# Feed forward with its down products one tile behind and all nine products as three single passes of halves; local attention with both turned halves copied by VectorE

## The chip, the cores and the metric

One Trainium2 chip, one core. The metric is the device time of one execution of the kernel, in microseconds (us). The engines are PE (TensorE), DVE (VectorE), ACT (ScalarE), POOL (GpSimd) and SP (SyncE, which issues the transfers here).

## The reference, cut to what matters

The kernel computes two blocks on x of shape (4, 1024, 128). The change touches only the last part, a transformer of two layers on 4096 tokens of width 128. Each layer does:

```python
h = shift_token(x)
q, k, v = split(h @ wqkv)              # 8 heads of 64, each q and k normalised and rotated
o = local_attention(q, k, v)           # windows of 64 queries against 128 keys, softmax
x = x + o @ wo
h = shift_token(x)
h = (h - mu) / sqrt(var + 1e-05) * lg + lb
h = h @ w1 + b1                        # 128 -> 2 * 341
a, g = split(h)
h = a * gelu(g)
x = x + h @ w2 + b2                    # 341 -> 128
```

## The kernel before, in words

Features lie on the 128 partitions and tokens along the free axis. The kernel is a row of phases; each is a block in which every engine has its own instruction list, and between phases all engines meet. The phases around the change run twice, once per layer: `shifted_copy`, an empty block in which SP waits for tables or weights (`wait_for`), `local_attention` (L1441), `shifted_copy`, `wait_for`, `feed_forward` (L1963).

`local_attention` takes four batches (NB) one after the other. A batch first projects q, k and v, and then has a head stage of 16 steps H (NH2): step H handles one half (`hf = H % 2`, four of eight heads) of 128 queries, so two steps make a pair, and there are eight pairs in a batch. The chain of one step goes over five engines. PE makes the scores (L1608); DVE adds the mask and takes the maximum of each of four blocks (`maximum`, L1863) and forms the bias (`bias`, L1872); ACT does four exponentials (`exponential`, L1755); DVE takes reciprocals of the sums in two halves (`inverse_sum`, L1880); POOL scales the probabilities in two halves (`divide`, L1950); PE turns them (`turn`, L1626) into PSUM bank 4 for even H and bank 5 for odd H; somebody copies the turned 128x512 tile to SBUF (`evacuate`); PE multiplies it with the values (`values`, L1644). Every second step ACT also copies an output tile (`leave_out`, L1770). Before the change ACT copies the turned tile of even H (L1765) and DVE that of odd H (L1886).

The order of each engine is written out by hand. PE at step H: scores(H+2), turn(H), values(H-1). ACT at step H: the four exponentials of H+1, then evacuate(H) if H is even. DVE at step H: four maxima and the bias of H+2, two reciprocals of H+1, then evacuate(H) if H is odd; in four even steps of the first three batches a piece of the next batch's split into halves (`split`).

`feed_forward` takes eight tiles of 512 tokens. Per tile PE does a centring product (`centre`, L2007), a variance product (`variance`, L2012), three pairs of up products (`up`, L2018, 128, 128 and 85 columns wide) and three down products (`down`, L2027), all in plain float32. ACT squares the centred tile (L2058), computes rstd by Ln and Exp (L2064, L2067) and does three Gelus (L2074); Ln/Exp and Gelu need different tables, so ACT loads a table twice per tile (L2061 and L2074). DVE normalises (L2096, L2099), forms the gated product hm (L2107) and adds the result to y (L2111). POOL does nothing. `centre` runs three tiles ahead, `variance` and the normalising two. The up results have two slots in PSUM, so an up pair waits for the hm of the pair two before. The first four tiles run in a loop of two tiles per turn (`Fori`, in `steps`), the last four are written out.

`product` (L78) is the kernel's way of making a float32 product from three passes in the type fp32r: high half times high half, and the two mixed ones. It is used elsewhere (the mixture-of-experts phase, tiles `mo_`, and the attention's projections); `upper` (L68) makes a high half with a cast, `lower` (L73) the low half with a subtraction.

## Time and profile before

| what | us |
|---|---|
| median of 3 runs | 2365.08 (2364.44 to 2366.29) |
| the profiled execution, its own time | 2369.75 |
| its span in the trace | 2368.0 |
| PE busy | 2027.0 (86%) |
| DVE busy | 1597.8 (67%) |
| ACT busy | 1333.3 (56%) |
| POOL busy | 895.2 (38%) |
| mean granted TensorE clock | 0.937 of full |

Busy shares are means over phases that have different limits, so the table does not say what bounds a single phase. In the rows of a timeline the columns are start in us, duration in us, engine, line, operation, output and inputs with shapes, count, and in brackets the idle time before and who ended it.

### The profile page before, as it was taken

How to read it: one execution, taken by the hardware profiler on the slowest of the kernel's cores; microseconds unless marked ns; L12 is line 12 of the kernel's file. 1: busy time of each engine (PE TensorE's matmuls, PEld its weight loads, DVE VectorE, ACT ScalarE, POOL GpSimd, SP SyncE). 2: the span in 40 equal slices, each digit the busy share in tenths (PEclk: the TensorE clock that was granted, in tenths of full speed). 3: DMA queues.
4: the chain of work that ended last, by engine and by line, in shares of the span. 5: the costliest groups of instructions: out<-in, count | busy, mean ns of one | idle time of the engine just before them, and what ended most of it. 6: DMA issues, size and time to landing. Idle time of an engine off the chain costs nothing. (4 is left out here: it accounts for less than half of the span.)

```text
span 2368.0 us, 41533 instructions
## 1 busy us (share of the span) xinstructions
PE 2027.0 (86%) x13932; PEld 1233.9 (52%) x13932; DVE 1597.8 (67%) x4189; ACT 1333.3 (56%) x2732; POOL 895.2 (38%) x808
## 2 busy tenths in 40 slices
PE   6958888877999998669999958988987788899877
PEld 3313333345777775347777635555552265566532
DVE  3639999947888886668888547557553465665634
ACT  4944344434666665224444348577675476867854
POOL 0359889920000001534444415435440054544500
PEclk9969999978999999879999979999998899999999
DMA  1023233212121111541220030100100011011000
GB/s 63 3 75 107 107 107 106 71 72 74 37 72 37 37 37 68 178 116 30 55 58 26 3 109 2 34 20 17 34 2 27 10 34 35 2 34 35 2 0 36
DMA packets 43184, 116.66 MB, mean 49 GB/s; under 512 B 4584, under 2 KB 13568, under 8 KB 40512
## 3 DMA queue, kind: packets, MB, share of 16 engines
q1 hardware_dynamic: 42976, 114.03, 16.0%
q8 instruction: 112, 1.84, 0.3%
q14 instruction: 96, 0.79, 0.1%
HBM read 82.69 MB, written 16.12 MB: 42 GB/s over the span
## 5 line engine op out<-in xcount | busy, mean ns | idle before, releaser
L524 POOL TENSOR_TENSOR ms_inp<-a_w,ms_Bb 128x1024 f32<-128x1024 f32 x128 | 296.1, 2354 | 30.4 <-DVE ms_st L552 19.6
L552 DVE TENSOR_TENSOR_SCAN ms_st<-ms_ring,ms_inp 128x1024 f32<-128x1024 f32 x128 | 286.6, 2279 | 21.1 <-POOL ms_inp L524 11.5
L588 PE MATMUL ms_p_y<-ms_st,k_consts 128*128 128x512 f32 x512 | 252.8, 619 | 51.4 <-DVE ms_st L552 51.4
L1755 ACT ACTIVATE at_sqq<-at_sqk,at_nb,at_rnq 128x128 f32<-128x128 f32 x512 | 246.4, 493 | 5.3 <-DVE at_nb L1872 5.3
L816 ACT ACTIVATE mo_hid<-mo_p_up,b_gw 128x512 f32<-128x512 f32 x256 | 169.6, 692 | 131.6 <-PE mo_p_up L82 130.9
L1831 DVE SCALAR_TENSOR_TENSOR at_oT<-at_bank,d_dv,d_tables 128x512 f32<-128x512 f32 x256 | 180.6, 747 | 85.8 <-ACT at_sqq L1715 42.7
L509 ACT ACTIVATE ms_ring<-a_delta 128x1024 f32<-128x1024 f32 x128 | 131.5, 1028 | 187.8 <-DVE ms_st L552 177.0
L1950 POOL TENSOR_TENSOR at_sqq<-at_sqq,at_rs 128x256 f32<-128x256 f32 x256 | 164.3, 651 | 165.5 <-DVE at_rs L1880 163.6
L1300 ACT ACTIVATE ba_pT<-ba_p_t 128x512 f32<-128x512 f32 x240 | 133.0, 596 | 163.6 <-PE ba_p_t L1184 161.7
L1151 POOL TENSOR_SCALAR_AFFINE_SELECT ba_pT<-ba_pT 128x512 f32<-128x512 f32 x224 | 138.8, 637 | 170.1 <-ACT ba_pT L1300 168.8
L588 PEld LDWEIGHTS ms_p_y<-ms_st,k_consts 128*128 128x128 f32 x512 | 89.0, 191 | 214.4 <-DVE ms_st L552 143.8
L75 DVE TENSOR_TENSOR mo_hid_lo<-mo_hid,mo_hid_hi 128x512 fp32r<-128x512 f32 x256 | 173.5, 691 | 14.8 <-ACT mo_hid_hi L820 9.7
L1945 POOL TENSOR_TENSOR at_q<-at_oT 128x512 f32<-128x512 f32 x64 | 101.9, 1592 | 204.6 <-DVE at_oT L1831 203.5
L1318 DVE CUSTOM_DVE_ANT_0 ba_dump<-ba_p_s,c_cm,ba_gmin 128x256 f32<-128x256 f32 x384 | 162.5, 478 | 23.0 <-PE ba_p_s L1166 20.5
L1626 PE MATMUL at_bank<-k_consts,at_sqq 128*128 128x128 f32 x512 | 115.6, 320 | 50.1 <-POOL at_sqq L1950 45.7
L2274 POOL MEMSET c_kst<- 128x1024 f32 x8 | 7.3, 951 | 391.7 <-SPq L188 391.7
L82 PE MATMUL at_bank<-at_sh_hi,d_qk_w_hi 128*128 128x512 f32 x256 | 125.0, 488 | 17.4 <-DVE at_oT L1831 17.4
L1166 PE MATMUL ba_p_s<-c_kst,c_qx 128*128 128x256 f32 (+1 forms) x512 | 120.3, 323 | 21.0 <-DVE ba_mask_r L70 15.5
L1863 DVE CUSTOM_DVE_ANT_0 at_sqk<-at_bank,d_masks 128x128 f32<-128x128 f32 x512 | 117.9, 287 | 30.0 <-PE at_bank L1608 29.9
L1166 PEld LDWEIGHTS ba_p_s<-c_kst,c_qx 128*128 128x128 f32 x512 | 87.3, 200 | 57.6 <-DVE ba_nmx L1318 22.8
L1626 PEld LDWEIGHTS at_bank<-k_consts,at_sqq 128*128 128x128 f32 x512 | 57.6, 153 | 101.5 <-issue 52.7
L82 PE MATMUL mo_p_up<-mo_h_hi,b_w_hi 128*128 128x512 f32 x256 | 102.5, 401 | 5.5 <-DVE mo_h_lo L75 5.5
(249 smaller groups left out, 4915.6 us busy)
## 6 DMA issues: line engine op xcount, KB each, us to landing
ms_Bb<-B_scratch SPq DMA_DIRECT2D x16, 2048.0 KB
mo_wb<-w_scratch SPq DMA_DIRECT2D x8, 2048.0 KB
at_v_mid<-at_v SPq DMA_DIRECT2D x24, 512.0 KB, 4.4
qk_scratch<-rq_hi SPq DMA_DIRECT2D x32, 256.0 KB, 4.5
c_kst<-qk_scratch SPq DMA_DIRECT2D x16, 416.0 KB
c_qx<-qk_scratch SPq DMA_DIRECT2D x64, 104.0 KB
bw_w_full<-in_W SPq DMA_DIRECT2D x2, 2048.0 KB
qk_scratch<-rq_lo SPq DMA_DIRECT2D x16, 256.0 KB, 4.4
```

What stands on the lines that cost most here:

```text
L75: return engine.tensor_tensor(lo.bitcast(F32R), full, hi, ALU.subtract)
L82: last = nc.tensor.matmul(out, w[i].bitcast(F32R), x[j].bitcast(F32R), start=start and n == 0, stop=stop and n == 2)
L524: nc.gpsimd.tensor_tensor(inp[:, at % NI, :], w[:, c, b * L:(b + 1) * L], Bb[:, q % 2, i, :], ALU.mult).then_inc(inp_done, 1)
L552: nc.vector.tensor_tensor_scan(st[:, at % NT, :], ring[place(b, k) % ND][:, :], inp[:, at % NI, :], 0.0, ALU.mult, ALU.add).then_inc(st_do ...
L588: last = nc.tensor.matmul(p_y[:, c, a, :], ident, st[:, at % NT, a * TILE:(a + 1) * TILE], start=False, stop=n == NS - 1)
L816: nc.scalar.activation(hid[:, i, :], p_up[:, i, :], ACT.Gelu_apprx_tanh, bias=bias).then_inc(gelu_done, 1)
L1166: last = nc.tensor.matmul(p_s[:, e, G % 2 * W2:G % 2 * W2 + k1 - k0], qx[:, slot, 4 * G + s, c0:c0 + QT].bitcast(F32R), kst[:, g // NI8 % ...
L1318: nc.vector.tensor_tensor_reduce(dump[:, u % 2, 0:width], p_s[:, G // 2, G % 2 * W2:G % 2 * W2 + width], mask_s[:, 1 if g % NI8 == 1 else ...
L1626: return nc.tensor.transpose(to[:, c * QT:(c + 1) * QT], block, ident)
L1755: nc.scalar.activation(pr[:, H % RP, c, :], ms[:, H % 2, c, :], ACT.Exp, bias=nb[:, H % 2, c:c + 1], scale=rnq[:, i, 4 * hf + c:4 * hf + c ...
L1831: last = nc.vector.scalar_tensor_tensor(out=turned[:, u % 2, a, :], in0=bank[2 * a + u % 2][:, :], scalar=W["scales"][:, 2 * z + a:2 * z + ...
L1950: nc.gpsimd.tensor_tensor(part, part, rs[:, H % 2, 2 * p:2 * p + 2].unsqueeze(2).to_broadcast([P, 2, QT]), ALU.mult).then_inc(pn_done, 1)
```

## The change

In `feed_forward` every up and down product becomes a `product` of halves. DVE makes the high and low half of the normalised tile (`fh`) and the high half of `hm`; POOL makes the low half of `hm`; the weights' halves are made at the start of the phase (high on DVE, low on POOL), from weights padded to 352 columns per side. The down products of tile t now stand among the up products of tile t+1, and adding to y moves with them. The `Fori` loop is gone, all eight tiles are written out. The empty `wait_for` block before `feed_forward` is gone, DVE waits for the weights itself. In `local_attention` `evacuate` leaves ACT's list and DVE does it for every H.

```diff
 local_attention
@@ scalar
-                def evacuate(H):
-                    act.wait_ge(t_done, H + 1)
-                    ...
-                    nc.scalar.activation(prT[:, 0, :], bank[4][:, :], ACT.Copy).then_inc(ev_done[0], 1)
-                        if H % 2 == 0:
-                            evacuate(H)
@@ vector
                 def evacuate(H):
+                    hf = H % 2
                     dve.wait_ge(t_done, H + 1)
                     if H % NH2 >= 2:
                         dve.wait_ge(av_done, H - 1)
-                    nc.vector.tensor_copy(prT[:, 1, :], bank[5][:, :]).then_inc(ev_done[1], 1)
+                    else:
+                        dve.wait_ge(qt_mm, 2 * (H // NH2) + 2)
+                    nc.vector.tensor_copy(prT[:, hf, :], bank[4 + hf][:, :]).then_inc(ev_done[hf], 1)
-                        if H % 2 == 1:
-                            evacuate(H)
-                        elif b + 1 < NB and 6 <= H - h0 < 14:
+                        evacuate(H)
+                        if H % 2 == 0 and b + 1 < NB and 6 <= H - h0 < 14:
                             split(b + 1, (H - h0 - 6) // 4, (H - h0 - 6) // 2 % 2)
 feed_forward
@@ tensor
-                    for a in range(2):
-                        last = nc.tensor.matmul(p_u[0:HW[r], 2 * n + a, :],
-                                                W["w1"][:, a * HID + r * P:a * HID + r * P + HW[r]], fh[:, j, :],
-                                                start=True, stop=True)
+                    for a in range(2):
+                        c0 = a * HIDP + r * P
+                        last = product(nc, p_u[0:HW[r], 2 * (u % 2) + a, :], [w[:, c0:c0 + HW[r]] for w in w1],
+                                       (fh_hi[:, t % 2, :], fh_lo[:, t % 2, :]), True, True)
                 def down(t, r):
-                    pe.wait_ge(hm_done, 3 * t + r + 3)
+                    pe.wait_ge(hlo_done, 3 * t + r + 1)
...
+                for t in range(NT + 1):
+                    if t < NT:
+                        pe.wait_ge(flo_done, t + 1)
+                    for r in range(3):
+                        if t < NT:
+                            up(t, r)
+                        if t > 0:
+                            down(t - 1, r)
+                    if t + 2 < NT:
+                        variance(t + 2)
+                    if t + 3 < NT:
+                        centre(t + 3)
@@ vector
+                    upper(nc.vector, fh_hi[:, t % 2, :], fh[:, :]).then_inc(fhi_done, 1)
+                    dve.wait_ge(fhi_done, t + 1)
+                    lower(nc.vector, fh_lo[:, t % 2, :], fh[:, :], fh_hi[:, t % 2, :]).then_inc(flo_done, 1)
...
+                    upper(nc.vector, hm_hi[0:HW[r], t % 2, r, :], hm[0:HW[r], r, :]).then_inc(hhi_done, 1)
...
+                for t in range(NT):
+                    for r in range(3):
+                        gated(t, r)
+                    if t > 0:
+                        leave_down(t - 1)
+                    if t + 2 < NT:
+                        normalise(t + 2)
+                leave_down(NT - 1)
@@ gpsimd
+                lower(nc.gpsimd, w1[1][:, :], W["w1"][:, :], w1[0][:, :]).then_inc(wlo_done, 1)
+                lower(nc.gpsimd, w2[1][:, :, :], W["w2"][:, :, :], w2[0][:, :, :]).then_inc(wlo_done, 1)
+                for t in range(NT):
+                    for r in range(3):
+                        u = 3 * t + r
+                        pool.wait_ge(hhi_done, u + 1)
...
+                        lower(nc.gpsimd, hm_lo[0:HW[r], t % 2, r, :], hm[0:HW[r], r, :], hm_hi[0:HW[r], t % 2, r, :]
+                              ).then_inc(hlo_done, 1)
 build
-                wait_for(nc, ff_loaded[n], 32)
```

## Rows read from the trace of the kernel before

**Rows 1.** Windows, head stage: length, busy PE, PEld, DVE, ACT, POOL, clock, DMA, GB/s.

```profile
1460.30:1489.10 28.80, 24.01 (x433) 16.79 (x432) 20.16 (x135) 28.76 (x109) 16.55 (x25) 0.99 0.01 3
```

**Rows 2.** Timeline of ACT, one pair of the head stage.

```profile
1470.43 0.49 ACT L1755 ACTIVATE at_sqq<-at_sqk,at_nb,at_rnq 128x128 f32<-128x128 f32 x1
...
1472.83 0.48 ACT L1755 ACTIVATE at_sqq<-at_sqk,at_nb,at_rnq 128x128 f32<-128x128 f32 x1
...
1474.74 0.58 ACT L1765 ACTIVATE at_qn<-at_bank 128x512 f32<-128x512 f32 x1
1475.22 0.49 ACT L1755 ACTIVATE at_sqq<-at_sqk,at_nb,at_rnq 128x128 f32<-128x128 f32 x1
```

**Rows 3.** Timeline of DVE, the same pair.

```profile
1473.04 0.69 DVE L1886 COPY at_qn<-at_bank 128x512 f32<-128x512 f32 x1
1473.78 0.29 DVE L1863 CUSTOM_DVE_ANT_0 at_sqk<-at_bank,d_masks 128x128 f32<-128x128 f32 x1
...
1474.74 0.16 DVE L1872 SCALAR_TENSOR_TENSOR at_nb<-at_mx,at_rnq 128x4 f32<-128x4 f32 x1
```

**Rows 4.** Timeline of PE, the even step's turn in the same pair.

```profile
1473.64 0.67 PE L1626 MATMUL at_bank<-k_consts,at_sqq 128*128 128x128 f32 x4
```

**Rows 5.** Instructions on the turned tile: durations min/median/max in ns, first and last start.

```profile
L1886 DVE COPY at_qn<-at_bank x64: 669/687/693, 1457.8 to 2252.4; 128x512 f32<-128x512 f32 x64
```

**Rows 6.** Timeline of feed forward, tiles in the loop.

```profile
1808.16 1.28 ACT L2074 ACT_TABLE_LOAD   x1 [1.23 <-PE ff_p_u L2018]
...
1817.40 0.75 DVE L2111 SCALAR_TENSOR_TENSOR d_y<-ff_p_d,d_dv,d_y 128x512 f32 x1 [2.00 <-PE ff_p_d L2027]
...
1828.40 0.75 DVE L2111 SCALAR_TENSOR_TENSOR d_y<-ff_p_d,d_dv,d_y 128x512 f32 x1 [2.01 <-PE ff_p_d L2027]
```

**Rows 7.** Timeline of feed forward, a written-out tile: PE, ACT, DVE.

```profile
1845.19 1.02 PE L2027 MATMUL ff_p_d<-ff_hm,d_w_w 128*128 128x512 f32 x2
...
1846.05 1.02 PE L2012 MATMUL ff_p_v<-ff_sq,k_consts 128*128 128x512 f32 x2
...
1845.39 0.68 ACT L2074 ACTIVATE ff_gg<-ff_p_u,d_dv 85x512 f32<-85x512 f32 x1 [2.07 <-PE ff_p_u L2018]
...
1848.11 0.63 ACT L2067 ACTIVATE ff_rstd<-ff_lnv 128x512 f32<-128x512 f32 x1
...
1849.24 1.28 ACT L2074 ACT_TABLE_LOAD   x1
...
1850.55 0.69 ACT L2074 ACTIVATE ff_gg<-ff_p_u,d_dv 128x512 f32<-128x512 f32 x1
...
1851.27 0.75 DVE L2107 SCALAR_TENSOR_TENSOR ff_hm<-ff_p_u,d_dv,ff_gg 128x512 f32<-128x512 f32 x1 [0.51 <-ACT ff_gg L2074]
...
1852.07 1.12 PE L2027 MATMUL ff_p_d<-ff_hm,d_w_w 128*128 128x512 f32 x2
```

**Rows 8.** Timeline of PE in the mixture-of-experts phase, two single passes one after the other.

```profile
563.16 0.40 PE L82 MATMUL mo_p_dn<-mo_hid_lo,b_w_hi 128*128 128x512 f32 x1
563.39 0.40 PE L82 MATMUL mo_p_dn<-mo_hid_hi,b_w_lo 128*128 128x512 f32 x1
```

**Rows 9.** Groups of DVE in the mixture-of-experts phase: count, busy us, mean ns.

```profile
L75 DVE TENSOR_TENSOR mo_hid_lo<-mo_hid,mo_hid_hi 128x512 fp32r<-128x512 f32 x256 | 173.5, 691 | 14.8 <-ACT mo_hid_hi L820 9.7
...
L70 DVE CAST mo_hid_hi<-mo_hid 128x512 fp32r<-128x512 f32 x128 | 54.1, 423 | 2.6 <-ACT mo_hid L816 2.5
```

**Rows 10.** Timeline, POOL and DVE where both work on SBUF alone.

```profile
1447.46 1.29 POOL L1945 TENSOR_TENSOR at_oT<-at_oT 128x512 f32<-128x512 f32 x1 [0.45 <-DVE at_oT L1831]
1448.01 1.28 DVE L1845 SCALAR_TENSOR_TENSOR at_k<-at_rn,at_oT 128x512 f32<-128x512 f32 x1 [0.63 <-ACT at_rn L1727]
...
1877.61 2.11 POOL L75 TENSOR_TENSOR d_qk_w_lo<-dw_qk_full,d_qk_w_hi 128x640 fp32r<-128x640 f32 x1 [110.65 <-DVE d_qk_w_hi L70]
```

**Rows 11.** Timeline, start and end of the first feed forward phase.

```profile
1795.30 0.60 ACT L2058 ACTIVATE ff_sq<-ff_p_c 128x512 f32<-128x512 f32 x1 [0.36 <-PE ff_p_c L2007]
...
1875.51 0.75 DVE L2111 SCALAR_TENSOR_TENSOR d_y<-ff_p_d,d_dv,d_y 128x512 f32<-128x512 f32 x1 [1.22 <-PE ff_p_d L2027]
```

More of the change, by code:

```diff
@@ L1414 @@
 HR = HID - 2 * P
+HIDP = 352
 LN_SCALE = 65536.0
@@ L1506, in local_attention @@
         t_done = m.sem("t_done")
-        ev_done = [m.sem("ev_act"), m.sem("ev_dve")]
+        ev_done = [m.sem(f"ev_done{n}") for n in range(2)]
         av_done = m.sem("av_done")
@@ L1960, in _, with feed_forward @@
                         divide(H, 1)
-def feed_forward(nc, tag, W, y, sh, center, mean, eps_col):
+def feed_forward(nc, tag, W, loaded, n_loads, y, sh, center, mean, eps_col):
     NT = T // TILE
@@ L1992, in feed_forward @@
         y_done = m.sem("y_done")
-        def steps(eng, step):
-            with eng.Fori(0, NT // 2 - 2) as p:
-                step(2 * p, 0, 3)
-                step(2 * p + 1, 1, 3)
-            for t in range(NT - 4, NT):
-                step(t, t % 2, NT - 1 - t)
+        fhi_done = m.sem("fhi_done")
+        flo_done = m.sem("flo_done")
+        hhi_done = m.sem("hhi_done")
+        hlo_done = m.sem("hlo_done")
+        whi_done = m.sem("whi_done")
+        wlo_done = m.sem("wlo_done")
         with nc.Block() as block:
@@ L2004, in _, with centre @@
             def _(pe):
[L2005 to L2016 removed]
+                def centre(t):
+                    if t >= 2:
+                        pe.wait_ge(xn_done, t - 1)
+                    nc.tensor.matmul(p_c[:, t % 2, :], center, sh[:, cols(t)], start=True, stop=True).then_inc(cen_mm, 1)
@@ L2043, in _ @@
-                nc.tensor.sem_inc(var_mm, 2)
-                nc.tensor.sem_inc(up_mm, 4)
-                nc.tensor.sem_inc(down_mm, 3)
-                centre(0, 0)
-                centre(1, 1)
-                variance(0, 0)
-                variance(1, 1)
-                centre(2, 0)
-                steps(nc.tensor, step)
+                    pe.wait_ge(hlo_done, 3 * t + r + 1)
+                    if r == 0 and t > 0:
+                        pe.wait_ge(y_done, t)
+                    product(nc, p_d[:, :], [w[0:HW[r], r, :] for w in w2],
+                            (hm_hi[0:HW[r], t % 2, r, :], hm_lo[0:HW[r], t % 2, r, :]), r == 0, r == 2).then_inc(down_mm, 1)
@@ new lines, in _ @@
+                centre(0)
+                centre(1)
+                variance(0)
+                variance(1)
+                centre(2)
+                pe.wait_ge(wlo_done, 2)
+                for t in range(NT + 1):
[10 more added lines that the diff above has]
+                        centre(t + 3)
@@ L2069, in step @@
-                def step(t, j, ahead):
-                    for r in range(3):
-                        n = (3 * j + r) % 2
-                        act.wait_ge(up_mm, 3 * t + r + 5)
-                        act.wait_ge(hm_done, 3 * t + r + 1)
-                        nc.scalar.activation(gg[0:HW[r], n, :], p_u[0:HW[r], 2 * n + 1, :], ACT.Gelu,
-                                             bias=W["b1"][0:HW[r], 3 + r:4 + r]).then_inc(gelu_done, 1)
-                    if ahead >= 2:
-                        inverse_deviation(t + 2, j)
-                    if ahead >= 3:
-                        square(t + 3, 1 - j)
@@ L2081, in _ @@
-                nc.scalar.sem_inc(sq_done, 2)
-                nc.scalar.sem_inc(ln_done, 1)
-                nc.scalar.sem_inc(rstd_done, 2)
-                square(0, 0)
-                square(1, 1)
-                inverse_deviation(0, 0)
-                inverse_deviation(1, 1)
-                square(2, 0)
-                steps(nc.scalar, step)
+                    if t >= 2:
+                        act.wait_ge(var_mm, t - 1)
+                    nc.scalar.activation(sq[:, t % 2, :], p_c[:, t % 2, :], ACT.Square).then_inc(sq_done, 1)
@@ new lines, in inverse_deviation @@
+                def inverse_deviation(t):
+                    nc.scalar.preload_act_table_set(LN_EXP)
+                    act.wait_ge(var_mm, t + 1)
+                    if t >= 1:
+                        act.wait_ge(rstd_done, t)
+                    nc.scalar.activation(lnv[:, :], p_v[:, :], ACT.Ln, bias=eps_col).then_inc(ln_done, 1)
+                    act.wait_ge(ln_done, t + 1)
+                    if t >= 2:
+                        act.wait_ge(xn_done, t - 1)
+                    nc.scalar.activation(rstd[:, t % 2, :], lnv[:, :], ACT.Exp, scale=-0.5).then_inc(rstd_done, 1)
@@ new lines, in _ @@
+                square(0)
+                square(1)
+                inverse_deviation(0)
+                inverse_deviation(1)
+                square(2)
+                for t in range(NT):
+                    for r in range(3):
+                        u = 3 * t + r
+                        act.wait_ge(up_mm, u + 1)
+                        if u >= 2:
+                            act.wait_ge(hm_done, u - 1)
+                        nc.scalar.activation(gg[0:HW[r], u % 2, :], p_u[0:HW[r], 2 * (u % 2) + 1, :], ACT.Gelu,
+                                             bias=W["b1"][0:HW[r], 3 + r:4 + r]).then_inc(gelu_done, 1)
+                    if t + 2 < NT:
+                        inverse_deviation(t + 2)
+                    if t + 3 < NT:
+                        square(t + 3)
```

128 lines of the change are left out of this document (59 added, 69 removed).

## The prediction

> **What bounds the kernel now.** I read the page's engine shares first: PE is busy 86% of the span, but that is a mean over phases, so it names no limit for the two phases that change. The next view is the windows by stage, the one after it the timeline of a single period in each stage; what a period costs, and which wait ends last in it, is read there.
>
> Head stage of local attention. Over 28.80 us ACT is busy 28.76, DVE 20.16, PE 24.01 and POOL 16.55 [rows 1]: ACT sets the pace, and the reader should look at its timeline alone. It issues one exponential every 0.48 us or so. An even step runs from 1470.43 to 1472.83, which is 2.40 (four exponentials and `leave_out`), an odd one from 1472.83 to 1474.74, which is 1.91, and then comes the copy of the even step's turned tile, which takes 0.48 of ACT's queue (1474.74 to 1475.22) [rows 2]. A pair is 4.79 us.
>
> Feed forward. Tiles in the loop take 1828.40 - 1817.40 = 11.00 us from one addition to y to the next [rows 6]. A plain product takes PE 0.86 (1846.05 - 1845.19) [rows 7], eleven of them 9.4 us, so PE is not the only limit. The rest is the Gelu table load: in the loop ACT sits idle for 1.23 us until PE's first up pair is there and only then loads the table for 1.28 [rows 6]. In the written-out tiles the same load stands ahead of the wait (1849.24, no idle time, and the Gelu follows it at 1850.55) [rows 7].
>
> **Attention, part by part.** 64 copies leave ACT and join 64 that DVE already does [rows 5] (the even steps are as many as the odd ones). ACT's own pair becomes 4.79 - 0.48 = 4.31. DVE has 28.80 - 20.16 = 8.64 us free in six pairs, 1.4 per pair, and is asked for one copy of 0.69 more, so the work fits; the question is where it stands in the chain. From the end of an even step's exponentials (1472.83) DVE does a reciprocal, the copy at 1473.04, the four maxima from 1473.78 and the bias at 1474.74 [rows 3]; the bias takes 0.16 and some 0.03 pass until ACT starts, so the exponentials of the second next step can start 1474.93 - 1472.83 = 2.10 after that end. Before, this was hidden for the even steps: ACT was still copying until 1475.22. For the odd steps there was no DVE copy in the chain at all. After it, every step has a copy in it. From one even step's start to the next: 2.40 + 2.10 = 4.50, against ACT's 4.31; for odd steps 1.91 + 2.10 = 4.01, hidden. If the copy were followed at once by the maxima (some of the 0.74 between them is slack; the copy lasts 0.69), 2.10 would be nearer 2.02 and the pair 4.42. So a pair gains 0.29 to 0.37, bounded above by 0.48 (ACT alone sets the pace) and below by nothing.
>
> The new wait on DVE is for the turn of even steps. Behind it in DVE's queue stand, in some steps, a piece of `split`, then the maxima of H+3, for which ACT waits. The turn of the even step starts at 1473.64 and lasts 0.67, until 1474.31 [rows 4], and DVE would come to it 0.2 after the odd step's exponentials, at 1474.96: 0.65 to spare, more with a shorter period only if PE keeps up; PE has 28.80 - 24.01 = 4.8 us free in six pairs, 0.8 per pair [rows 1], and the pair shrinks by 0.3. The pieces of `split` (0.42 and 0.69, the cast and the subtraction of [rows 9]) come before odd steps' maxima, where 4.50 - 4.01 = 0.49 of cover stands; only the longer one sticks out, 0.1 or 0.2, four times per layer's three batches at most, under 1.5 us in all.
>
> Per batch there are eight pairs. The first has no `leave_out` and at a clock still granted at half PE sets its pace, the last has no maxima behind it; I count six gains of 0.29 to 0.37, 1.7 to 2.2 us. PE's and ACT's work after the stage waits for its last step, so it is carried to the end. Eight batches (four, two layers): 14 to 18, I take **15 us**. Bounds: 0, and 8 batches x 7.5 x 0.48 = 29.
>
> **Feed forward, part by part.** Durations: a single pass of 512 columns is issued every 563.39 - 563.16 = 0.23 us [rows 8], so a product of halves takes 0.70 and a plain one 0.86. PE per tile: 9 x 0.70 + 2 x 0.86 = 8.0, against 9.4. DVE per tile: before 3 x 0.75 + 0.75 + 0.69 + 0.55 = 4.2; added 4 casts of 0.42 and a subtraction of 0.69 [rows 9], 6.6. POOL: three subtractions. The nearest rows are 1.29 for 512 columns and 2.11 for 640 of fp32r [rows 10], scaled 1.69; 3.9 to 5.1 per tile.
>
> The period is set by neither engine alone but by a chain, which I read from a written-out tile [rows 7]. Let the third up pair of tile t end at 0 (1845.19, where the down product starts). The Gelu starts at 0.20, then come a table load, Ln, Exp (1848.11), the square, the second table load (1849.24) and the first Gelu of tile t+1 at 5.36; hm starts at 6.08, and PE gets the slot at 6.88. The third up pair is two products of halves, 2 x 0.70 = 1.40: **8.28**. PE's own list until that pair is 3 down, 4 up, variance and centre: 7 x 0.70 + 2 x 0.86 = 6.6, so it waits 0.3 and the chain rules. DVE: rstd is ready at 1848.74, that is 3.55, and normalising with its halves takes 0.72 + 0.59 + 0.46 + 0.65 = 2.4 (starts, each with its wait), until 6.0; hm can start at 6.08, so it is hidden by less than 0.1. The down products are one tile behind, so POOL's low halves have some 4 us of cover; without the delay that 1.3 to 1.7 plus cast would stand in the chain. The table load stands ahead of its wait in all eight tiles.
>
> The phase: as before `sq` of tile 2 starts at 1795.30 [rows 11]; the table is loaded by 1797.2, the first Gelu starts then, hm at 1797.9, PE goes on at 1798.7, and the third up pair of tile 0 ends at 1800.1. The weights' halves (704 + 384 columns on POOL at 1.29/512 to 2.11/640 us per column, 2.7 to 3.6, behind 0.9 of casts) start with the phase some 10 us before and are hidden. Then 5 x 8.28, one of 8.2 (no square; DVE's 6.0 rules), one of 6.3 (no normalising, PE alone), to 1856.0. The tail: Gelu, hm, cast, POOL's 1.29, down 0.70 and y: 0.2 + 0.7 + 0.75 + 0.5 + 1.35 + 0.95 + 0.75 = 5.2, to 1861.2. Before, y's last addition ended at 1876.26 [rows 11]. Gain 15.1; the second phase has the same rows and starts at full clock, where DVE's extra 1.1 for the halves is not hidden at first: 14.4. Together **29.5 us**. The empty block: no row has it alone; the gaps between phases without and with one differ by 0.2 to 0.5, I take 0.4, twice, **0.8**; bounds 0 and 1.5.
>
> The Trainium skill ("SBUF — State Buffer", section "SBUF: two separate sides") says that VectorE and GpSimd hold a shared port pair exclusively for a whole instruction, and that the other one blocks. The trace agrees: DVE's instruction with two SBUF inputs, issued at 1448.01 while POOL works until 1448.75, is shown with 1.28 [rows 10], where one of that kind and size takes 0.69 [rows 9]. In the new feed forward POOL always works beside such instructions of DVE.
>
> By the rows: with POOL at 1.29 its three subtractions end at about 3.9 in the frame above, while DVE's own SBUF-only work of normalising begins at 4.3, so only hm's casts are held up, and they have cover. This is in the sum as nothing.
>
> **The sum.** 15 + 29.5 + 0.8 = 45.3 us. Against the profiled execution's 2369.75 (its span is 2368.0) that gives 2324.5; the median is 4.67 lower, so 2365.08 - 45.3 = **2320 us**.
>
> **Rivals.**
> - Attention gives nothing (A): DVE's chain is so much longer, by an idle quarter of a microsecond here and there, that the pair stays at 4.79. It needs 2.40 instead of 2.10 for the chain. For it: DVE's margin is thin, and DVE would be some 90% busy (20.16 + 6 x 0.69 in 27 us). Against: the 2.10 is measured with the copy in it. Time: 2365 - 30.3 = 2335.
> - The port (B): POOL needs 1.69 per subtraction. Then its three end at 4.7, normalising (its SBUF-only part from 4.3) ends at 6.4 or later instead of 6.0, hm is late and each of 12 tiles takes 0.35 longer, 4.2 us; if normalising is also held up by a whole further subtraction of 1.29, 1.2 more in each of 12 tiles, 15 us. The first gives 2324, the second 2335. The skill's rule of the exclusive pair, named above, is this one; the mechanism is one tile's normalising waiting for the one before's low halves.
> - ACT alone (C): the chain hides DVE, the pair is 4.31; 8 x 6.5 x 0.48 = 25 instead of 15: 2310.
> - Feed forward gains only by leaving the loop (D), because single passes behind plain products don't come at 0.23: period 8.8 to 9.1 as in the last plain tiles: 16 x 0.6 = 10 us less: 2330.
> - Slower (E): DVE in the head stage comes to the even step's turn before PE is done with it. Each such wait lands in the chain of the next maxima. To eat the 30.3 us of feed forward too, 48 pairs must each be 0.63 over 4.79, so the chain 3.03 and not 2.10, with the turn 0.93 + 0.65 = 1.6 us later against DVE than it is. Time beyond 2370.
>
> **How the numbers follow.** The forecast (2314 to 2326) 0.50; A 0.12; B 0.13; C 0.10; D 0.10; E 0.05. The range reaches from C's 2309 to A and B's 2337 and leaves out E, the far parts of B and D together with A. No change to the other side than E is seen; within 0.2% (4.7 us, about what a measurement of this kernel can tell from no change) would take A, B and D together: 0.03. Faster 0.92, slower 0.05.
>
> **What would show it.** Head stage: no L1765 rows, 128 copies on L1886 of 0.69, even steps' starts 4.4 to 4.5 apart (E: DVE idle before the copy, ended by PE L1626; C: 4.3). Feed forward: y's additions 8.3 apart, PE busy near 97% there; single passes 0.23 apart; no idle time ahead of a table load that PE ends; POOL's subtraction 1.3 (B: 1.7, or DVE's L75 shown at over 1 us); the phase 75 us from its first product to the last addition, instead of 91. Wrong would be, above all, a period over 8.7, which one late engine in a chain with margins under 0.1 to 0.3 can bring about, or a head stage not shorter than before.

## The result: faster, by somewhat less than forecast

The changed kernel takes 2328.86 us (median of 4 runs, 2326.73 to 2330.07), the kernel before 2365.68 on the same chip: ratio 0.9843, 95% interval 0.9827 to 0.9858, or 37 us less (34 to 41). The forecast was 45.3 less and 2320, with a range from 2309 to 2337.

Between the two profiled executions the span fell from 2368.0 to 2327.2, that is 40.8. Not all of it is the change's. The rows below are the last one of the shifted copy ahead of the first attention phase, from the timelines of VectorE (before, then after): 4.5 us were gone by then, in phases that are the same in both.

```profile
1399.17 0.06 DVE L1437 MEMSET d_sh<- 64x1 f32 x1
```

```profile
1394.65 0.06 DVE L1438 MEMSET d_sh<- 64x1 f32 x1
```

So the comparison goes by stages of the traces. The first column sums the eight head stages, each from the start of its first exponential to that of its last; the second sums both feed forward phases, from the start of the first square to the end of the last addition to y.

| kernel | head stages, us | feed forward, us |
|---|---|---|
| before | 296.3 | 176.5 |
| changed | 284.0 | 153.3 |
| forecast for it | 281.3 | 147.0 |

The change is worth 12.3 and 23.2. The gap in which the empty block stood, from the last copy of ScalarE to the first square, is 5.25 and 2.77 instead of 6.00 and 3.60, so 0.75 and 0.83 shorter, 1.58: together 37.1.

**Head stage.** The windows view has five pairs of a batch with pieces of `split` and five of the last batch of the layer, which has none (columns as in [rows 1]).

```profile
1458.05:1480.73 22.68, 19.64 (x352) 13.32 (x352) 20.57 (x124) 22.11 (x87) 13.43 (x20) 1.00 0.01 3
1731.18:1753.12 21.94, 20.49 (x362) 13.68 (x360) 19.00 (x120) 21.90 (x87) 12.21 (x21) 1.00 0.01 3
```

The second is 4.39 us per pair with ScalarE busy 21.90 of 21.94, as in [rows 1] but with one copy less per pair. Its own pair would be 4.31; the rest is a wait that the busy time hides, at the end of every odd step. One odd step of that batch, from its first exponential to that of the next step (timeline, all engines):

```profile
1744.32 0.67 PE L1609 MATMUL at_bank<-at_k,at_q 64*64 64x128 f32 x16
1744.37 0.48 ACT L1756 ACTIVATE at_sqq<-at_sqk,at_nb,at_rnq 128x128 f32<-128x128 f32 x1
...
1744.59 0.69 DVE L1880 COPY at_qn<-at_bank 128x512 f32<-128x512 f32 x1
...
1745.19 0.28 DVE L1854 CUSTOM_DVE_ANT_0 at_sqk<-at_bank,d_masks 128x128 f32<-128x128 f32 x1
...
1745.80 0.48 ACT L1756 ACTIVATE at_sqq<-at_sqk,at_nb,at_rnq 128x128 f32<-128x128 f32 x1
...
1746.15 0.16 DVE L1863 SCALAR_TENSOR_TENSOR at_nb<-at_mx,at_rnq 128x4 f32<-128x4 f32 x1
...
1746.19 0.19 ACT L1756 ACTIVATION_READ_ACCUMULATOR at_sqq<-at_sqk,at_nb,at_rnq 128x1 f32 x1
...
1746.35 0.49 ACT L1756 ACTIVATE at_sqq<-at_sqk,at_nb,at_rnq 128x128 f32<-128x128 f32 x1
```

The step takes 1.98 and not 1.91, as its last interval is 0.55 instead of 0.48: the bias is out at 1746.31, and the read of the accumulator, which otherwise runs under the next exponential, fills the gap (in one odd step of each batch the interval is 0.61). The chain over VectorE gives just this time: the copy starts 0.22 into the step, the maxima 0.60 later, right as the copy ends, the bias 0.96 after them and the exponential 0.20 after that. The scores were through at 1744.99, some 0.2 ahead of the maxima. The first row of the windows is 4.54 per pair, and there ScalarE is idle for 0.57. GpSimd is busy 13.43 for 20 divisions there, and 12.21 for 21 in the second; this turns out to be the point. The copies are what was expected of [rows 5] (instructions on the turned tile: min/median/max ns):

```profile
L1880 DVE COPY at_qn<-at_bank x128: 685/689/693, 1450.6 to 2222.3; 128x512 f32<-128x512 f32 x128
```

**Feed forward.** One period from ScalarE's timeline, to be held against [rows 6] and [rows 7]:

```profile
1821.85 0.68 ACT L2079 ACTIVATE ff_gg<-ff_p_u,d_dv 85x512 f32<-85x512 f32 x1 [1.77 <-PE ff_p_u L82]
1822.56 1.28 ACT L2058 ACT_TABLE_LOAD   x1
1823.85 0.69 ACT L2062 ACTIVATE ff_lnv<-ff_p_v,k_eps_col 128x512 f32<-128x512 f32 x1
1824.57 0.63 ACT L2066 ACTIVATE ff_rstd<-ff_lnv 128x512 f32<-128x512 f32 x1
1825.11 0.58 ACT L2055 ACTIVATE ff_sq<-ff_p_c 128x512 f32<-128x512 f32 x1
1825.71 1.28 ACT L2079 ACT_TABLE_LOAD   x1
1827.00 1.43 ACT L2079 ACTIVATE ff_gg<-ff_p_u,d_dv 128x512 f32<-128x512 f32 x2
1830.21 0.68 ACT L2079 ACTIVATE ff_gg<-ff_p_u,d_dv 85x512 f32<-85x512 f32 x1 [1.77 <-PE ff_p_u L82]
```

From third Gelu to third Gelu 8.36 us, without a gap from the first table load to the second Gelu: the chain that was forecast with 8.28, and no idle time ahead of a table load. The tiles before the last two keep that pace. The end doesn't (timelines of VectorE and TensorE, first phase):

```profile
1840.42 0.74 DVE L2120 SCALAR_TENSOR_TENSOR d_y<-ff_p_d,d_dv,d_y 128x512 f32<-128x512 f32 x1
...
1841.30 0.47 PE L82 MATMUL ff_p_d<-ff_hm_hi,ff_w_hi 128*128 128x512 f32 x1 [0.79 <-DVE d_y L2120]
...
1846.43 0.75 DVE L2110 SCALAR_TENSOR_TENSOR ff_hm<-ff_p_u,d_dv,ff_gg 85x512 f32<-85x512 f32 x1 [0.85 <-ACT ff_gg L2079]
...
1847.55 0.74 DVE L2120 SCALAR_TENSOR_TENSOR d_y<-ff_p_d,d_dv,d_y 128x512 f32<-128x512 f32 x1
...
1848.44 0.47 PE L82 MATMUL ff_p_d<-ff_hm_hi,ff_w_hi 128*128 128x512 f32 x1 [2.06 <-DVE d_y L2120]
...
1850.81 0.75 DVE L2120 SCALAR_TENSOR_TENSOR d_y<-ff_p_d,d_dv,d_y 128x512 f32<-128x512 f32 x1 [2.52 <-PE ff_p_d L82]
```

`p_d` is one bank, so TensorE can't begin the down products of a tile before the tile ahead has been added to y, and in VectorE's order that addition stands behind the third gated product of the next tile. While a period is set by ScalarE this costs nothing. In the last two tiles TensorE waits for it, first 0.79 and then 2.06 us. In the second phase, after the same wait, TensorE's clock was granted at 0.56 of full over the nine last passes (columns as above):

```profile
2311.96:2315.84 3.88, 3.88 (x9) 2.58 (x9) 0.00 (x0) 0.00 (x0) 0.55 (x1) 0.56 0.00 0
1848.44:1850.77 2.33, 2.33 (x9) 1.58 (x9) 0.00 (x0) 0.00 (x0) 0.55 (x1) 1.00 0.00 0
```

Those passes took 3.88 us, and in the first phase, at full clock, 2.33.

### The profile page after: what moved, and what is told of

It reads as the page before. It is cut to its first block and busy times, and to the rows that moved or that the text cites. A ratio compares the mean times of both kernels' runs of the same rounds, so it can differ in the third digit from the quotient of the medians.

```text
span 2327.2 us, 41811 instructions
## 1 busy us (share of the span) xinstructions
PE 1997.4 (86%) x14076; PEld 1257.1 (54%) x14076; DVE 1682.8 (72%) x4337; ACT 1309.3 (56%) x2668; POOL 961.0 (41%) x860
## 5 line engine op out<-in xcount | busy, mean ns | idle before, releaser
L588 PEld LDWEIGHTS ms_p_y<-ms_st,k_consts 128*128 128x128 f32 x512 | 89.4, 191 | 215.6 <-DVE ms_st L552 144.6
L1854 DVE CUSTOM_DVE_ANT_0 at_sqk<-at_bank,d_masks 128x128 f32<-128x128 f32 x512 | 117.8, 286 | 16.6 <-PE at_bank L1609 14.7
```

Source lines behind the costliest of these rows:

```text
L588: last = nc.tensor.matmul(p_y[:, c, a, :], ident, st[:, at % NT, a * TILE:(a + 1) * TILE], start=False, stop=n == NS - 1)
```

## The experiments

All were timed beside the kernel before, by five rounds (three where said). An interval is some 3 us to each side, so whole times tell apart what differs by more than 4 or 5 us; where less is at stake, the stage in the trace decides. Of the head stages' sum some 2 us are no property of a kernel: the second pair of a batch, where the clock rises, took from 4.7 to 6.2. (Pairs are counted from the start of an odd step.) Batches in which it took the same are a finer measure: 35.64 us for one with pieces of `split` in the changed kernel, 34.87 for one without. In the same way, the end of a feed forward phase at TensorE's lower clock adds up to 1.6 us to the last column.

| kernel | median | ratio to before (95%) | head stages | feed forward |
|---|---|---|---|---|
| changed | 2328.9 | 0.9843 (0.9827 to 0.9858) | 284.0 | 153.3 |
| attention alone | 2352.7 | 0.9952 (0.9940 to 0.9965) | 283.0 | |
| feed forward alone | 2342.8 | 0.9907 (0.9891 to 0.9924) | | 154.4 |
| tiles written out | 2356.7 | 0.9967 (0.9954 to 0.9979) | | 166.1 |
| new order, plain products | 2350.1 | 0.9938 (0.9925 to 0.9950) | | 163.3 |
| short pieces of split | 2321.6 | 0.9818 (0.9803 to 0.9833) | 278.3 | |
| copy between reciprocals | 2328.5 | 0.9848 (0.9835 to 0.9862) | 282.8 | |
| short low halves | 2328.2 | 0.9843 (0.9828 to 0.9858) | | 152.6 |
| new tail | 2322.9 | 0.9822 (0.9807 to 0.9837) | | 149.3 |
| shorter chain | 2321.8 | 0.9824 (0.9809 to 0.9839) | | 149.4 |
| pieces in halves | 2326.3 | 0.9838 (0.9825 to 0.9852) | 282.6 | |
| three together | 2317.0 | 0.9802 (0.9788 to 0.9815) | 282.0 | 145.1 |
| pieces moved, with the two of feed forward | 2316.4 | 0.9799 (0.9786 to 0.9812) | 280.1 | 144.6 |

**1. Attention alone.** `local_attention` of the changed kernel in the kernel before.

> The kernel before with the attention half of the change alone (VectorE copies both turned halves). Theory from the profile after: the pair of head steps is 4.4 us instead of 4.79 and the split pieces cost about 0.7 us in each of six batches, so the eight head stages give back 12 us: about 2353.5. The prediction's own step was 15 us (2350). Rival (attention gives nothing, the gain seen after is the feed forward's or the run's own spread): 2363 or more.

Measured 11.4 us less by the ratio (8 to 14), 13 by the head stages, where the theory had 12; nothing of it depends on the feed forward. The rival falls.

**2. Feed forward alone.** The rest of the change, with attention as before.

> The kernel before with the feed forward half alone (down products a tile behind, halves, written out, the empty block gone); attention as before. Theory: the two phases are 11 to 13.8 us shorter by the profiles, 24.8 with the block: about 2341. The prediction's step was 30.3 (2335). The sum with the attention half alone should be the whole gain of 36.8; if the two sums differ from it by over 3 us, the parts act on each other.

22 us less by the ratio (18 to 26), 22.1 by the phases and 1.6 for the block. By the ratios 11.4 + 22 = 33.4, 3.6 less than the whole gain of 37; that is more than the 3 us that the expectation had named, but within the intervals. By the stages 13.3 + 22.1 + 1.6 = 37.0, against 37.1. So no run shows that the halves of the change act on each other. In this run TensorE's clock fell to half in both tails.

**3. The tiles written out.**

```diff
-            with eng.Fori(0, NT // 2 - 2) as p:
-                step(2 * p, 0, 3)
-                step(2 * p + 1, 1, 3)
-            for t in range(NT - 4, NT):
-                step(t, t % 2, NT - 1 - t)
+            for t in range(NT):
+                step(t, t % 2, min(3, NT - 1 - t))
```

> The kernel before with its feed forward tiles all written out instead of four of them in a loop; plain products, the old order, the loads as before. Theory: the Gelu table load then stands ahead of its wait in all tiles, the four loop tiles cost 9.4 us (11 plain products of 0.86) instead of 11.0: 4 x 1.6 x 2 phases = 12.8 us less, 2353. Rival (the loop's price is not the table load but the order of the products): no more than 3 us less, 2362 or more.

The phases are 10.4 us shorter, the whole 7.8 by the ratio (5 to 11): less than the 12.8 expected, as the period is 9.56 and not 9.4, but far from the rival's 3. The table load does what was said; ScalarE's timeline has it right behind the square, with no wait ahead of it, and the Gelu directly after (the kernel before first, with what the late load of [rows 6] cost TensorE; then this kernel):

```profile
1810.98 1.12 PE L2027 MATMUL ff_p_d<-ff_hm,d_w_w 128*128 128x512 f32 x2 [1.20 <-DVE ff_hm L2107]
```

```profile
1802.38 0.58 ACT L2055 ACTIVATE ff_sq<-ff_p_c 128x512 f32<-128x512 f32 x1
1802.98 1.28 ACT L2071 ACT_TABLE_LOAD   x1
1804.28 0.69 ACT L2071 ACTIVATE ff_gg<-ff_p_u,d_dv 128x512 f32<-128x512 f32 x1
```

**4. The new order with plain products.** In the changed feed forward each `product(...)` is again one plain `matmul`, and the casts and subtractions are gone; attention is as in the kernel before.

> The feed forward of the change with its order (down products a tile behind, written out, no empty block) but plain products in place of the halves; attention as before. Theory: PE sets the period, 11 x 0.86 = 9.4 us, so the order gives nothing over the written-out loop and the halves are worth 9.4 - 8.34 = 1.1 in each of some 12 tiles: about 2353 less the block's 1.5, 2351, and 10 to 13 us slower than the feed forward with halves. Rival (the delay itself is what shortens the period, the halves being worth nothing): within 3 us of the feed forward half alone, about 2342.

14.7 us less than before by the ratio (12 to 18). The windows view over three periods shows TensorE busy for the whole stretch, 9.44 each:

```profile
1815.24:1843.57 28.33, 28.33 (x67) 12.09 (x66) 12.42 (x19) 19.27 (x25) 0.00 (x0) 1.00 0.00 1
```

So of the 23 us of feed forward 10.4 come from leaving the loop, 2.8 from the new order, and 9 to 10 from the halves, which take TensorE from 9.44 to under 8.36 per tile. The price of the plain products was forecast too high, though: 7 us in whole times and 9.0 in the phases, not 10 to 13: four periods of a phase are 1.1 apart, 9.44 against 8.35, its start and its last tiles are not. The rival, that the delay alone does it, falls.

**5. Short pieces of split** (three rounds).

```diff
-  upper(nc.vector, sh_hi[:, j, :], sh[:, cols(2 * b + j)])
+  cut = 16 if b > 0 else TILE
+  upper(nc.vector, sh_hi[:, j, 0:cut], sh[:, bass.ds((2 * b + j) * TILE, cut)])
```

and the same for the subtraction.

> The changed kernel with the pieces of split that stand in the head stages of batches 1 to 3 (the cast and the subtraction, 512 columns each) cut to 16 columns; the rest of sh_hi and sh_lo keeps what batch 0 left, so the projections of later batches work on the wrong values. Theory: the split pieces cost what the profile shows between batches with and without them, 0.7 us in each of six batches: all eight head stages take 34.9 us from first to last exponential, instead of 35.6 in six of them, 4.4 us less in all, about 2324.5. The prediction's figure was under 1.5 us in all. Rival (the last batch of a layer is shorter for another reason, such as the clock or what stands behind the stage): the six stay at 35.6.

The head stages fell by 5.7 us, some 4.5 of it beyond the second pairs, and the pairs with a piece from 4.58, 4.73 and 4.56 to 4.38: the pieces are the cause. But not by their length on VectorE. In the changed kernel a step with the subtraction looks like this (timeline, all engines):

```profile
1560.09 1.72 POOL L1943 TENSOR_TENSOR at_sqq<-at_sqq,at_rs 128x256 f32<-128x256 f32 x2 [1.15 <-DVE at_rs L1871]
...
1560.65 0.68 DVE L75 TENSOR_TENSOR at_sh_lo<-d_sh,at_sh_hi 128x512 fp32r<-128x512 f32 x1
...
1561.86 0.44 PE L1627 MATMUL at_bank<-k_consts,at_sqq 128*128 128x128 f32 x2 [0.60 <-POOL at_sqq L1943]
...
1562.23 0.34 PE L1645 MATMUL at_bank<-at_qn,at_v_mid 128*64 128x64 f32 x4
...
1562.84 0.34 PE L1609 MATMUL at_bank<-at_k,at_q 64*64 64x128 f32 x4
...
1563.58 0.29 DVE L1854 CUSTOM_DVE_ANT_0 at_sqk<-at_bank,d_masks 128x128 f32<-128x128 f32 x1 [0.32 <-PE at_bank L1609]
```

and with 16 columns like this:

```profile
1558.68 1.18 POOL L1945 TENSOR_TENSOR at_sqq<-at_sqq,at_rs 128x256 f32<-128x256 f32 x2 [1.11 <-DVE at_rs L1873]
...
1559.31 0.58 DVE L75 TENSOR_TENSOR at_sh_lo<-d_sh,at_sh_hi 128x16 fp32r<-128x16 f32 x1
1559.44 0.92 PE L1627 MATMUL at_bank<-k_consts,at_sqq 128*128 128x128 f32 x4 [0.16 <-POOL at_sqq L1945]
```

In the second, VectorE's 16 columns are shown with 0.58 us, longer than a whole cast of 512 (0.42), and the pair is not longer for it. In the first, VectorE's instruction begins as GpSimd's first division ends, and GpSimd's pair of divisions takes 1.72 instead of 1.18, 0.54 more. The second half of the turn waits for that, then the values, and the scores of the next step behind them in TensorE's queue, on which the next maxima wait for 0.32. A piece costs what it takes from GpSimd. The Trainium skill ("SBUF — State Buffer", section "SBUF: two separate sides") has a shared port pair that GpSimd, or an instruction of VectorE with two SBUF inputs, holds exclusively from start to end; both traces agree for the subtraction, each with the other engine as the one that waits.

**6. The copy between the two reciprocals.**

```diff
                             inverse_sum(H + 1, 0)
-                            inverse_sum(H + 1, 1)
-                        evacuate(H)
+                        evacuate(H)
+                        if H + 1 < h0 + NH2:
+                            inverse_sum(H + 1, 1)
```

> The changed kernel with the copy of turned step H placed between the two reciprocals of step H+1 instead of behind both. Theory: the chain from an even step's last exponentials through reciprocal, copy, four maxima and bias has VectorE idle for 0.34 us before the second reciprocal; with the copy there the chain is 0.34 to 0.69 shorter, and the pair comes down from 4.38 to ScalarE's own 4.31 (eight stages x 7 x 0.07 = 4 us less, 2325, split pieces hidden too then: up to 8 less, 2321). Rival (TensorE isn't done with turning H at that place, as its own chain through GpSimd's division is as long): VectorE waits for the turn before the copy, the second reciprocal and the division behind it come later, and the pair is 4.5 or more: 2333 or more.

No change: 0.9848 against 0.9843, and a pair without a piece is 4.37 as before. With a cast in the way a pair is 4.50 or 4.48, not 4.58 or 4.56. VectorE comes to the maxima earlier, and waits for the scores instead (its timeline in that kernel):

```profile
1735.66 0.29 DVE L1854 CUSTOM_DVE_ANT_0 at_sqk<-at_bank,d_masks 128x128 f32<-128x128 f32 x1 [0.39 <-PE at_bank L1609]
```

The second reciprocal is behind the copy, so the second division, turn, values and scores come later: the rival's chain, at no more than the 4.37 of before. The run moves the copy and that reciprocal at once, so it does not show that the copy cost nothing where it stood; in the changed kernel the maxima start at its end, as shown above. It shows that a second chain, over GpSimd and TensorE, is as long when the copy goes first.

**7. Short low halves** (three rounds).

```diff
-  lower(nc.gpsimd, hm_lo[0:HW[r], t % 2, r, :], hm[0:HW[r], r, :], hm_hi[0:HW[r], t % 2, r, :])
+  lower(nc.gpsimd, hm_lo[0:HW[r], t % 2, r, 0:32], hm[0:HW[r], r, 0:32], hm_hi[0:HW[r], t % 2, r, 0:32])
```

> The changed kernel with GpSimd's three low halves of hm per tile cut from 512 columns to 32, and the pass of the down product that used them reading the high half instead, so the output lacks the low halves' share. Theory: GpSimd's 1.28 us per subtraction holds VectorE's casts up (0.82 to 0.96 instead of 0.43) but under cover, so the period stays 8.34; only the tail, where the last low half stands before the last product, gets up to 1 us shorter: within 2 us of the changed kernel's 2329. Rival (the port is what the feed forward lost against the forecast): VectorE's casts all at 0.43, the period 8.2 or less and the phases 2 us or more shorter each: 2324 or less.

The period stays 8.35, and the whole is 2328.2. The groups of the stretch from 1790 to 1840 us (count, busy us, mean ns) show what was taken away, first in the changed kernel, then here:

```profile
L75 POOL TENSOR_TENSOR ff_hm_lo<-ff_hm,ff_hm_hi 128x512 fp32r<-128x512 f32 (+1 forms) x19 | 24.4, 1286 | 27.2 <-DVE ff_hm_hi L70 27.2
...
L70 DVE CAST ff_hm_hi<-ff_hm 128x512 fp32r<-128x512 f32 (+1 forms) x19 | 11.9, 628 | 0.7
```

```profile
L70 DVE CAST ff_hm_hi<-ff_hm 128x512 fp32r<-128x512 f32 (+1 forms) x19 | 8.1, 426 | 0.6
L75 POOL TENSOR_TENSOR ff_hm_lo<-ff_hm,ff_hm_hi 128x32 fp32r<-128x32 f32 (+1 forms) x18 | 4.5, 252 | 45.4 <-DVE ff_hm_hi L70 45.4
```

GpSimd lengthens VectorE's casts by 0.2 on average, and no period by anything. The same contention costs nothing here and 0.2 to 0.36 us a piece in attention.

**8. A new tail** (three rounds).

```diff
-                    if r == 0 and t > 0:
+                    if r == 0 and 0 < t < NT - 1:
                         pe.wait_ge(y_done, t)
-                    product(nc, p_d[:, :], ...
+                    product(nc, (p_v if t == NT - 1 else p_d)[:, :], ...
```

VectorE reads the same bank, and makes the last low half itself, so the run changes two things.

> The changed kernel with the last tile's down products in the bank of the variance (so that they don't wait for the addition to y of the tile before), and the last of the three low halves of that tile made by VectorE. Theory: this takes away the wait of 2.06 us of TensorE before the last three down products, which are then done but for the last as soon as the other tile's; the last addition starts 1.9 us behind the one before it or less, instead of 3.3, and where TensorE's granted clock fell to half in that wait (4.8 instead of 3.3) that is gone too. 2 to 3.5 us less per phase, 5 in all: about 2324. Rival (the end of the phase is bound by the halves on GpSimd, not by the bank): the last addition starts within 0.5 us of where it does now.

The last addition now starts 1.13 us behind the one before it, not 3.3 or 4.8, in both phases (that one itself comes some 0.7 later than it did), and the clock stays full:

```profile
1846.18 0.74 DVE L2125 SCALAR_TENSOR_TENSOR d_y<-ff_p_d,d_dv,d_y 128x512 f32<-128x512 f32 x1
...
1847.31 0.75 DVE L2125 SCALAR_TENSOR_TENSOR d_y<-ff_p_v,d_dv,d_y 128x512 f32<-128x512 f32 x1 [0.39 <-PE ff_p_v L82]
```

From the sixth addition to the last it is 9.04 us against 10.39 in the first phase and 9.01 against 11.95 in the second, 4.3 together; the phases are 4.0 shorter. The wait of 2.06 us is gone, and no tail of the three kernels with this edit shows the lower clock. The low half on VectorE has a share in it: the last product still waits for that half, 0.46 us, and GpSimd's, at 1.27 instead of 0.69, would have come some 0.6 later (an estimate from these durations). The two were not run apart.

```profile
1845.57 0.69 DVE L75 TENSOR_TENSOR ff_hm_lo<-ff_hm,ff_hm_hi 85x512 fp32r<-85x512 f32 x1
...
1846.31 0.50 PE L82 MATMUL ff_p_v<-ff_hm_hi,ff_w_hi 85*128 85x512 f32 x1 [0.46 <-DVE ff_hm_lo L75]
```

**9. A shorter chain** (three rounds). The square of tile t+3 is issued behind the first Gelu of tile t+1, and the low half of the normalised tile behind the next tile's first gated product.

```diff
+                        if r == 0 and 3 <= t + 2 < NT:
+                            square(t + 2)
                     if t + 2 < NT:
                         inverse_deviation(t + 2)
-                    if t + 3 < NT:
-                        square(t + 3)
```

> The changed kernel with the square of tile t+3 moved from behind the second exponential table's work to behind the next tile's first Gelu, and with the low half of the normalised tile made behind the next tile's first product with the gate instead of ahead of it. Theory: ScalarE's chain sets the period (8.34), the square is 0.58 of it and VectorE's low half would be late by 0.69 next: with both out of it TensorE's own 27 x 0.23 + 2 x 0.86 = 8.0 rules; 5 or 6 periods per phase x 0.34 x 2 = 3.5 to 4 us less, about 2325. Rival (the period is TensorE's already): 8.34 stays.

The period is 7.98. The windows view over four of them, changed kernel first:

```profile
1798.75:1832.15 33.40, 32.81 (x127) 22.31 (x126) 28.32 (x45) 25.74 (x33) 15.42 (x12) 1.00 0.00 0
```

```profile
1795.17:1827.01 31.84, 31.84 (x127) 22.72 (x126) 28.11 (x46) 25.66 (x33) 16.94 (x12) 1.00 0.00 1
```

TensorE is now busy all the time, with the same 127 passes, at the 8.0 that the prediction counted for it. So what set the 8.34 was the chain from which the edit took the square, with ScalarE's rows without a gap in it, as theory and prediction had it, or VectorE's low half close behind it; the two moves were not run apart.

**10. The pieces in halves.** Each piece of `split` in two of 256 columns, one in each even step.

> The changed kernel with each piece of split in the head stages cut in two of 256 columns (0.22 to 0.25 and 0.36 us instead of 0.43 and 0.69), one behind the copy of each of the eight even steps instead of four of 512 columns behind four of them. Theory: a piece costs only what sticks out of the slack of some 0.3 us before an odd step's maxima, 0.2 for a cast and 0.36 for a subtraction now; halves stick out by 0.1 or nothing: 0.4 to 0.7 less in each of six batches, 2.5 to 4.5 in all, 2325. Rival (VectorE's total work is what counts, the pair being bound by its busy time): the same work costs the same, 2329, and the six batches stay at 35.6.

A miss: the stages gained 1.4 us, and of that only 0.12 in each of six batches (35.52 instead of 35.64) is the edit's, the rest stands in second pairs. The halves are not half as long. The subtraction of 256 columns is shown with 0.79, more than that of 512 (0.68), as GpSimd was on the port, and its two pairs are 4.64 and 4.61 (timeline):

```profile
1554.25 1.19 POOL L1945 TENSOR_TENSOR at_sqq<-at_sqq,at_rs 128x256 f32<-128x256 f32 x2 [0.76 <-DVE at_rs L1873]
...
1554.93 0.79 DVE L75 TENSOR_TENSOR at_sh_lo<-d_sh,at_sh_hi 128x256 fp32r<-128x256 f32 x1
```

Eight pieces meet GpSimd where four did. The rival (VectorE's total work counts) doesn't hold either, since the casts in halves, at 0.57 and 0.62, left their pairs at 4.37 and 4.44.

**11. Three together.**

> The changed kernel with the edits of three experiments together: the split pieces in halves, the square and the low half off the chain, and the last tile's down products in the variance's bank with its last low half on VectorE. Theory: the savings lie in different stages or, in the feed forward, in different tiles, so they add: 3.5 for the split, 4 for the periods (7.98 instead of 8.34, as measured), 5 for the tails: 2329 - 12.5 = 2316. Rival (with the period TensorE's own, the tail's saving overlaps with the chain's): 2320.

2317.0, a ratio of 0.9802, whose interval (to 0.9815) lies clear of the changed kernel's (from 0.9827): about 10 us faster than it and 47 than the kernel before. Most of it is the feed forward's. The feed forward phases are 145.1, 8.2 less; the two savings there were 4.0 and 3.9 alone, so they add. The 3.5 for the split, on which the sum of 2316 also counted, did not come (experiment 10): its 2317.0 is right in part by luck.

**12. The pieces moved.** The two feed forward edits, and the pieces whole again in steps 0, 2, 14 and 15.

> The two feed forward edits (tail and chain) together with the split pieces whole again (512 columns), but in other steps: behind the copies of head steps 0 and 2, where TensorE at half clock sets the pace, and of steps 14 and 15, where no maxima follow. Theory: a piece costs what it takes from GpSimd's division of the same moment by holding the port both use, and that only where division, turn, values, scores and maxima set the pace; in steps 0, 2, 14 and 15 they don't, so the six batches come down from 35.5 or 35.6 to 34.9: 6 x 0.65 = 4 us less than the version with the pieces in halves (2317.0): 2313. Rival (the pieces cost their own length on VectorE wherever they stand): no less than 2317.

Half a miss: 2316.4, and the stages are 1.9 us shorter than in the version before, not 4; a batch with pieces takes 35.28 instead of 35.52, not the 34.9 of the theory. The times of the two kernels, 2316.4 and 2317.0, can't be told apart, so it is the stages that speak against the rival. In steps 14 and 15 the pieces cost nothing: the pairs behind the fourth are 4.38 or less, and from a batch's last exponential to the next one's first it is 54.9 us, as in the changed kernel. In step 0 the cast lengthened its pair by 0.23, of which the next pair, where the clock rises, gave 0.18 back; in step 2 the subtraction cost its 0.36, as the clock was full again by then and it met the divisions just as in experiment 5:

```profile
1547.88 1.72 POOL L1943 TENSOR_TENSOR at_sqq<-at_sqq,at_rs 128x256 f32<-128x256 f32 x2 [1.75 <-DVE at_rs L1871]
1548.44 0.68 DVE L75 TENSOR_TENSOR at_sh_lo<-d_sh,at_sh_hi 128x512 fp32r<-128x512 f32 x1
...
1549.65 0.44 PE L1627 MATMUL at_bank<-k_consts,at_sqq 128*128 128x128 f32 x2 [0.60 <-POOL at_sqq L1943]
```

## Why the prediction was right, and where it was not

The sign and the range held, and so did the two mechanisms that carry the gain; two costs were priced too low, and the sum was 8 us too large. By its own steps:

- **ScalarE loses a copy per pair, VectorE has room for it: right.** Where no piece of `split` is in the way, a pair is 4.38, a little under the 4.42 to 4.50 forecast, and a batch gains 2.3, forecast 1.7 to 2.2. The chain "reciprocal, copy, maxima, bias" is the right one: it takes 1.98 and not 2.10, as the maxima come 0.60 behind the copy's start and not 0.74 as in [rows 3]. (The 4.42 does not come out of those rows, whose slack of 0.74 - 0.69 = 0.05 gives 4.45.) What the prediction did not have is the second chain, over division, turn, values and scores, which ends only 0.2 earlier; it takes over when a piece of `split` delays it, and in experiment 6. The first pair, to which the prediction gave nothing, gained 0.48: 3.83 from the start of step 0 to that of step 2, instead of 4.31.
- **"Under 1.5 us in all" for the pieces of `split`: wrong, and the step that failed in attention.** They cost 0.75 in each of six batches, 4.5 us by the pairs (5.7 by the stages of experiment 5, second pairs included). The prediction priced them as time in VectorE's queue. They cost time in GpSimd's. The prediction had this contention in view, but only for the feed forward, where experiment 7 shows that it costs nothing; rival B was the right mechanism at the wrong place. Without the pieces eight batches at 2.27 would have gained 18, more than the 15; with them it came to 12.3 (1.4 of the difference lies in second pairs). So two errors of opposite sign stand in this term, and that it is off by only 2.7 is in part luck.
- **The period of 8.28: right** (8.34), with the chain over ScalarE as its cause (experiment 9), the single passes 0.23 apart, the table load ahead of its wait, and GpSimd's low half at 1.29. Rival B's 1.69 was scaled from a row of 640 columns with 2.11 [rows 10], beside which VectorE was at casts (1877.04 to 1878.33 in its timeline); in the changed kernel 704 columns took 1.72.
- **"One of 6.3" and "the tail 5.2": wrong, and the step that failed in feed forward.** In the first phase the periods' 0.07 make 0.35, the start 0.1, the last two tiles took 1.0 more than forecast and the tail 0.9 more: 12.8 gained from [rows 11]'s start on, instead of 15.1. The prediction counted TensorE alone there and didn't look at the order of VectorE, in which the addition that frees `p_d` comes behind the third gated product: TensorE waits 0.79 and then 2.06 for it. In the second phase a clock of 0.56 came with the second wait, 1.6 more: 10.5 gained instead of 14.4. Experiment 8 takes the wait of 2.06 and the lower clock away; the 0.79 stays.
- **The block: 1.6 instead of 0.8,** just above the upper bound that was given.

Of the rivals, A falls by experiment 1, D by experiment 4 and the period, E by the pairs. B falls for the feed forward by experiment 7. C's pair of 4.31 was nearer than 4.50, but VectorE's chain is not hidden, as C has it.

What stays open: why TensorE's clock fell in one tail and not in the other of the same run. Seven of the kernels have the wait of 2.06 us, in 14 tails; the clock fell in seven of them, in two only after one or more passes at full clock, and in neither phase always. So the wait goes with the lower clock, but doesn't settle it. The medians moved by 2 to 3 us more than the stages of their edits in experiments 8 and 9; by the ratios, 5.0 and 4.5 against 4.0 and 3.9, most of that is gone.

## What to carry to other kernels

When work moves to an engine with time to spare, price it at every engine that shares a resource with it: a filler instruction on VectorE that fits its own queue still lengthens a GpSimd instruction that a chain waits on, and cutting it in two made more such meetings here and gained next to nothing; put it in steps where nobody waits for GpSimd. When a pipeline is delayed by a tile, walk through its last two tiles with every engine's order and every single buffer, as the steady period hides waits that the end pays in full. Of a gain that comes with writing a loop out, measure that part alone: here it was nearly half of the feed forward's.

## What the runs showed of the hardware

- An instruction of VectorE on 16 columns that comes while GpSimd is at a division is shown with 0.57 us, and one of 256 columns with up to 0.85, against 0.42 and 0.68 for a cast and a subtraction of 512 that get in first; GpSimd's pair of divisions is then 1.45 or 1.72 instead of 1.19. With the 16 and the 512 columns the one that comes first delays the other by some 0.15 less than what it still has to do.
- Over the nine last passes of the second feed forward phase TensorE's granted clock was 0.56 of full, near its 1.2 GHz level, after 2.06 us without a product, and the passes came 0.43 us apart instead of 0.23; after the same wait in the first phase it was full. Over all kernels it fell in 7 of 14 such tails, and in none of the six of the kernels without that wait, where the longest one over the last two tiles was 0.79.
- Leaving a loop of four tiles moved ScalarE's table loads ahead of its waits and was worth some 5 us in each of two phases, without any change to the work.
